# Linear attention with output and query products ahead of the value products, and memory attention with its readout one unit later

**Trace summary.** How to read it: one execution, slowest core, us unless ns; L and a number is a source line. 1 busy time by engine, 2 the same in 40 slices (tenths; PEclk the granted TensorE clock), 3 DMA queues, 4 the chain that set the end, 5 groups by cost and what they waited for, 6 DMA issues and landing times. The chain is left out here.

```text
span 4947.2 us, 74700 instructions
## 1 busy us (share of the span) xinstructions
PE 4205.8 (85%) x25323; PEld 3379.0 (68%) x25324; DVE 2622.0 (53%) x5961; ACT 2039.2 (41%) x5254; POOL 887.2 (18%) x714
## 2 busy tenths in 40 slices
PE   5886999999786874799999999699989998888692
PEld 3554899999564753678777778577767776565671
DVE  5787988987454334444443444433333333676633
ACT  4775666665122431333333333333333332666140
POOL 1002333332000420000000000122222222000145
PEclk9897999999897985899999999899999999899596
DMA  1001000000001001200000000100010000000344
GB/s 60 16 13 41 1 0 0 0 0 1 30 15 39 1 24 47 69 5 5 5 1 5 5 5 5 62 5 9 9 50 10 9 9 18 14 11 7 95 134 127
DMA packets 100239, 119.04 MB, mean 24 GB/s; under 512 B 13776, under 2 KB 81200, under 8 KB 99760
## 3 DMA queue, kind: packets, MB, share of 16 engines
q1 hardware_dynamic: 93152, 97.25, 6.1%
q0 software_dynamic: 6864, 18.75, 1.4%
HBM read 93.03 MB, written 22.94 MB: 23 GB/s over the span
## 5 line engine op out<-in xcount | busy, mean ns | idle before, releaser
L1145 ACT ACTIVATE peer_tab<-peer_sims 128x128 f32<-128x128 f32 x1024 | 305.6, 392 | 0.0
L1152 POOL TENSOR_TENSOR peer_tab<-peer_sims 128x2048 f32<-128x2048 f32 x64 | 244.6, 3842 | 290.0 <-ACT peer_sims L1129 260.8
L1200 DVE SCALAR_TENSOR_TENSOR peer_tab<-peer_tab,peer_th 128x2048 f32<-128x2048 f32 x128 | 294.9, 2346 | 0.3
L1624 DVE COPY mha_ks<-bank 128x512 f32<-128x512 f32 x128 | 88.5, 691 | 353.3 <-PE bank L1589 350.8
L1217 PE MATMUL bank<-ident,peer_tab 128*128 128x128 f32 x2048 | 247.0, 274 | 20.0 <-DVE peer_tab L1200 20.0
L1217 PEld LDWEIGHTS bank<-ident,peer_tab 128*128 128x128 f32 x2048 | 233.7, 142 | 33.6 <-DVE peer_tab L1200 21.2
L1267 PE MATMUL bank<-peer_wd,peer_hh 128*128 128x256 f32 x1024 | 242.1, 380 | 1.8 <-DVE peer_hh L1258 1.8
L1729 PE MATMUL bank<-mha_wo,mha_oT 128*128 128x256 f32 x1024 | 242.1, 379 | 0.0
L1240 PE MATMUL bank<-peer_hT,peer_wg 128*128 128x256 f32 x1024 | 241.9, 379 | 0.0
L643 DVE TENSOR_TENSOR moe2a_b<-moe2a_a,bank 128x512 f32<-128x512 f32 x104 | 71.6, 688 | 296.4 <-PE bank L556 273.2
L631 POOL TENSOR_TENSOR moe2a_hh_lo<-moe2a_hh,moe2a_hh_hi 128x512 fp32r<-128x512 f32 x104 | 141.1, 1356 | 401.4 <-ACT moe2a_hh_hi L622 385.5
(11 more groups left out here) (519 smaller groups left out, 11143.1 us busy)
## 6 DMA issues: line engine op xcount, KB each, us to landing
m_y_rows<-moe_y SPq DMA_DIRECT2D x79, 128.0 KB
att_ctxT<-in_ctxT_dram SPq DMA_DIRECT2D x32, 256.0 KB, 2.6
x<-in_x_dram SPq DMA_DIRECT2D x4, 1024.0 KB, 9.4
lin_ctxT<-in_ctxT_dram SPq DMA_DIRECT2D x16, 256.0 KB, 2.7
mem_ctxT<-in_ctxT_dram SPq DMA_DIRECT2D x16, 256.0 KB, 2.8
mem_ctx<-in_ctx_dram SPq DMA_DIRECT2D x16, 256.0 KB, 2.9
t_scratch<-mha_hTf SPq DMA_DIRECT2D x8, 512.0 KB, 2.7
moe2a_hTf<-t_scratch SPq DMA_DIRECT2D x8, 512.0 KB, 3.6
```

The costliest lines, as they stand in the source:

```text
L1145: i = nc.scalar.activation(tab[g][h][:, b * P:(b + 1) * P], sims[:, g, h, P:2 * P], ACT.Identity, bias=sims[:, g, h, b:b + 1])
L1152: nc.gpsimd.tensor_tensor(out=tab[g][h][:].rearrange("p (a b) -> p a b", b=P), in0=sims[:, g, h, P:2 * P].unsqueeze(1).broadcast_to([P, NB ...
L1200: nc.vector.scalar_tensor_tensor(out=tab[g][h][:], in0=tab[g][h][:], scalar=th[:, g, h:h + 1], in1=tab[g][h][:], op0=ALU.is_ge, op1=ALU.mu ...
L1624: nc.vector.tensor_copy(ks[:, s % 2, :], K[:]).then_inc(ks_ready, 1)
```

**Timings so far.**

| | before |
|---|---|
| median of three runs | 4942.19 us (4939.81 to 4942.88) |
| the profiled execution's own time | 4948.9 us |
| its span | 4947.2 us |
| TensorE busy, mean granted clock | 4205.8 us (85%), 0.915 |
| VectorE, ScalarE, GpSimd busy | 2622.0, 2039.2, 887.2 us |
| linear attention, 1245 to 1530 us of the span | TensorE 231.78, VectorE 154.07, ScalarE 57.03, GpSimd 11.85 us busy; granted clock 0.89 |
| memory attention, 1815 to 1990 us | TensorE 79.14, VectorE 81.91, ScalarE 19.21, GpSimd 14.89 us busy; granted clock 0.54 |

**Computes.**

```python
# layer 1, linear attention: 16 heads of width 16
q = query @ Wq.T
gate = sigmoid(query @ Wg.T + bg)
k, v = split(kv @ Wkv.T, 2, axis=-1)
q, k = feature_map(q), feature_map(k)      # where(x > 0, x + 1, exp(x)), by head
kv_summary = einsum('bhsd,bhse->bhde', k, v)
k_sum = k.sum(axis=-2)
z = 1.0 / (einsum('bhld,bhd->bhl', q, k_sum)[..., None] + 1e-6)
attn = einsum('bhld,bhde->bhle', q, kv_summary) * z
out = (attn * gate) @ Wo.T

# layer 2, memory attention: one head, the context rows are keys and values
scores = einsum('bsd,bmd->bsm', hidden_states, memory_tokens) / sqrt(D)
scores = where(memory_mask[:, None, :], scores, -1e30)
attn = softmax(scores, axis=-1)
readout = einsum('bsm,bmd->bsd', attn, memory_tokens)
out = where(any(memory_mask, axis=-1)[:, None, None], readout, 0)
```

**Modification.** In linear attention the input transposes of unit t+1 go ahead of the output products of unit t-1, and the query products ahead of the value products; ScalarE reads the input bank first and does both exponents ahead of the copy of the values. The banks and their turns stay as they were.

In memory attention the program is written out over all units. TensorE does the scores of unit t, then the readout of unit t-1, the input transposes of unit t+1 and the transposes of unit t's probabilities. VectorE does maximum (t), residual (t-1), statistics (t+2), normalization of the probabilities (t), rows (t+2). The additive mask and the flags of valid rows are made once for the whole stage. The scores are kept with their sign turned, so that the maximum is found as a minimum and enters ScalarE's exponent as its bias, in one instruction for each group; the subtraction on VectorE is gone. There are four pairs of context buffers, and the statistics of the first two units don't wait for the mask's load.

```diff
--- before.py
+++ after.py
@@ -2935,13 +2935,13 @@
                 result_pe(pe, t - 1, g)
         if not is_last(t):
             keys_pe(pe, t + 1, nxt)
+            input_pe(pe, t + 1)
         if not is_first(t):
             for g in range(GU):
                 out_pe(pe, t - 1, g)
         if not is_last(t):
-            input_pe(pe, t + 1)
+            queries_pe(pe, t + 1)
             values_pe(pe, t + 1, nxt)
-            queries_pe(pe, t + 1)
         apply_pe(pe, t, par, 0)
         apply_pe(pe, t, par, 1)
         if not is_last(t):
@@ -2953,10 +2953,10 @@
             for g in range(GU):
                 result_act(act, t - 1, g)
         if not is_last(t):
+            input_act(act, t + 1)
             map_act(act, t + 1, 0)
-            input_act(act, t + 1)
+            map_act(act, t + 1, 1)
             values_act(act, t + 1, nxt)
-            map_act(act, t + 1, 1)
             gate_act(act, t + 1, nxt)
 
     def unit_dve(dve, t, par):
@@ -2996,8 +2996,8 @@
             pe.wait_ge(weights_in, n_in)
             keys_pe(pe, 0, 0)
             input_pe(pe, 0)
+            queries_pe(pe, 0)
             values_pe(pe, 0, 0)
-            queries_pe(pe, 0)
             gate_pe(pe, 0)
             unit_loop(pe, unit_pe)
             for g in range(GU):
@@ -3008,10 +3008,10 @@
         @block.scalar
         def _(act):
             act.wait_ge(weights_in, n_in)
+            input_act(act, 0)
             map_act(act, 0, 0)
-            input_act(act, 0)
+            map_act(act, 0, 1)
             values_act(act, 0, 0)
-            map_act(act, 0, 1)
             gate_act(act, 0, 0)
             unit_loop(act, unit_act)
             for g in range(GU):
@@ -3044,32 +3044,36 @@
     nc, args, bank, x = core.nc, core.args, core.bank, core.x
     st = Stage(core, "mem")
     sb, sem = st.sb, st.sem
-    ctxT = [sb(f"ctxT{i}", [P, C, UNIT]) for i in range(2)]
-    ctx = [sb(f"ctx{i}", [P, GU, D]) for i in range(2)]
+    BUFS = 4
+    ctxT = [sb(f"ctxT{i}", [P, C, UNIT]) for i in range(BUFS)]
+    ctx = [sb(f"ctx{i}", [P, GU, D]) for i in range(BUFS)]
     keep = sb("keep", [P, NG, S], U8)
-    neg, valid = sb("neg", [P, GU, S]), sb("valid", [P, GU])
+    pos, valid = sb("pos", [P, NG, S]), sb("valid", [P, NG])
     xn = sb("xn", [P, GU, D])
     stats, mv = sb("stats", [P, GU, 6]), sb("mv", [P, GU, 2])
     ve, rstd = sb("ve", [P, GU]), sb("rstd", [P, GU])
     hT = sb("hT", [P, C, UNIT])
     pr = sb("pr", [P, GU, S])
-    smax, rsum = sb("smax", [P, GU]), sb("rsum", [P, GU])
+    nmax, rsum = sb("nmax", [P, GU]), sb("rsum", [P, GU])
     pbd = sb("pbd", [P, GU, P])
     pT = sb("pT", [P, UNIT])
 
     weights_in, passed = sem("weights_in"), st.passed()
-    ctx_in = [sem(f"ctx_in{i}") for i in range(2)]
+    ctx_in = [sem(f"ctx_in{i}") for i in range(BUFS)]
     var_ready, rstd_ready, xn_ready, zeroed = sem("var_ready"), sem("rstd_ready"), sem("xn_ready"), sem("zeroed")
-    hT_filled, hT_ready, scored, s_read, shifted, e_ready = (sem(n) for n in ("hT_filled", "hT_ready", "scored", "s_read", "shifted", "e_ready"))
+    masks_made = sem("masks_made")
+    hT_filled, hT_ready, scored, s_read, m_ready, e_ready = (sem(n) for n in ("hT_filled", "hT_ready", "scored", "s_read", "m_ready", "e_ready"))
     p_ready, pT_filled, pT_ready, y_ready, y_used = (sem(n) for n in ("p_ready", "pT_filled", "pT_ready", "y_ready", "y_used"))
-    norm_chain, soft_chain = Chain(sem("norm_chain"), 2), Chain(sem("soft_chain"), 5)
+    norm_chain, soft_chain = Chain(sem("norm_chain"), 2), Chain(sem("soft_chain"), 3)
     FB, SB, TB, YB = bank[0], bank[1], bank[2], bank[3]
 
     def group_x(t, g):
         return x[:, bass.ds(t * (GU * D) + g * D, D)]
 
-    def norm_dve(dve, t):
+    def stats_dve(dve, t):
         norm_chain.begin(t)
+        if t:
+            dve.wait_ge(xn_ready, t)
         for g in range(GU):
             i = nc.vector.bn_stats(stats[:, g, :], group_x(t, g))
         i.then_inc(norm_chain.sem, 1)
@@ -3080,13 +3084,15 @@
         i.then_inc(norm_chain.sem, 1)
         dve.wait_ge(norm_chain.sem, norm_chain.next())
         nc.vector.tensor_scalar(ve[:], mv[:, :, 1], LN_EPS, None, ALU.add).then_inc(var_ready, 1)
+        norm_chain.end()
+
+    def rows_dve(dve, t):
         dve.wait_ge(rstd_ready, t + 1)
         if some(t):
             dve.wait_ge(hT_filled, t)
         for g in range(GU):
             i = nc.vector.tensor_scalar(xn[:, g, :], group_x(t, g), mv[:, g, 0:1], rstd[:, g:g + 1], ALU.subtract, ALU.mult)
         i.then_inc(xn_ready, 1)
-        norm_chain.end()
 
     def norm_pool(pool, t):
         pool.wait_ge(var_ready, t + 1)
@@ -3107,9 +3113,10 @@
             act.wait_ge(scored, t)
         nc.scalar.activation(hT[:].rearrange("p c t -> p (c t)"), FB[:], ACT.Copy).then_inc(hT_ready, 1)
 
-    def scores_pe(pe, t, par):
+    def scores_pe(pe, t):
+        par = t % BUFS
         pe.wait_ge(hT_ready, t + 1)
-        pe.wait_ge(ctx_in[par], (t // 2 + 1) * 32)
+        pe.wait_ge(ctx_in[par], (t // BUFS + 1) * 32)
         if some(t):
             pe.wait_ge(s_read, t)
         for b in range(2 * GU):
@@ -3118,34 +3125,36 @@
                                      ctxT[par][:, c, b * S:(b + 1) * S], start=(c == 0), stop=(c == C - 1))
         i.then_inc(scored, 1)
 
-    def softmax_dve(dve, t):
+    def mask_dve(dve):
+
+        nc.vector.tensor_reduce(out=valid[:], in_=keep[:], axis=AX.X, op=ALU.max)
+        nc.vector.tensor_scalar(pos[:], keep[:], 1.0, -BIG, ALU.subtract, ALU.mult).then_inc(masks_made, 1)
+        dve.wait_ge(masks_made, 1)
+
+    def max_dve(dve, t):
+
         soft_chain.begin(t)
-        kp, wide = keep[:, bass.ds(t * GU, GU), :], [P, GU, S]
-
-        nc.vector.tensor_reduce(out=valid[:], in_=kp, axis=AX.X, op=ALU.max)
-        nc.vector.tensor_scalar(neg[:], kp, 1.0, BIG, ALU.subtract, ALU.mult).then_inc(soft_chain.sem, 1)
-        dve.wait_ge(soft_chain.sem, soft_chain.next())
         dve.wait_ge(scored, t + 1)
-        nc.vector.scalar_tensor_tensor(out=pr[:], in0=SB[:, 0:GU * S].rearrange("p (g k) -> p g k", k=S), scalar=float(D) ** -0.5,
-                                       in1=neg[:], op0=ALU.mult, op1=ALU.add).then_inc(s_read, 1)
+        nc.vector.scalar_tensor_tensor(out=pr[:], in0=SB[:, 0:GU * S].rearrange("p (g k) -> p g k", k=S), scalar=-float(D) ** -0.5,
+                                       in1=pos[:, t * GU:(t + 1) * GU, :], op0=ALU.mult, op1=ALU.add).then_inc(s_read, 1)
         dve.wait_ge(s_read, t + 1)
-        nc.vector.tensor_reduce(out=smax[:], in_=pr[:], axis=AX.X, op=ALU.max).then_inc(soft_chain.sem, 1)
-        dve.wait_ge(soft_chain.sem, soft_chain.next())
-        nc.vector.tensor_tensor(out=pr[:], in0=pr[:], in1=smax[:].unsqueeze(2).broadcast_to(wide), op=ALU.subtract).then_inc(shifted, 1)
+        nc.vector.tensor_reduce(out=nmax[:], in_=pr[:], axis=AX.X, op=ALU.min).then_inc(m_ready, 1)
 
     def exp_act(act, t):
-        act.wait_ge(shifted, t + 1)
-        nc.scalar.activation(pr[:], pr[:], ACT.Exp).then_inc(e_ready, 1)
+        act.wait_ge(m_ready, t + 1)
+        for g in range(GU):
+            i = nc.scalar.activation(pr[:, g, :], pr[:, g, :], ACT.Exp, bias=nmax[:, g:g + 1], scale=-1.0)
+        i.then_inc(e_ready, 1)
 
     def normalize_dve(dve, t):
-        soft_chain.begin(t, 2)
         dve.wait_ge(e_ready, t + 1)
         nc.vector.tensor_reduce(out=rsum[:], in_=pr[:], axis=AX.X, op=ALU.add).then_inc(soft_chain.sem, 1)
         dve.wait_ge(soft_chain.sem, soft_chain.next())
         nc.vector.reciprocal(rsum[:], rsum[:]).then_inc(soft_chain.sem, 1)
         dve.wait_ge(soft_chain.sem, soft_chain.next())
-        nc.vector.tensor_tensor(out=rsum[:], in0=rsum[:], in1=valid[:], op=ALU.mult).then_inc(soft_chain.sem, 1)
+        nc.vector.tensor_tensor(out=rsum[:], in0=rsum[:], in1=valid[:, t * GU:(t + 1) * GU], op=ALU.mult).then_inc(soft_chain.sem, 1)
         dve.wait_ge(soft_chain.sem, soft_chain.next())
+        soft_chain.end()
         if some(t):
             dve.wait_ge(pT_filled, t)
         dve.wait_ge(zeroed, 1)
@@ -3169,7 +3178,8 @@
             act.wait_ge(y_ready, t)
         nc.scalar.activation(pT[:], TB[:, 0:UNIT], ACT.Copy).then_inc(pT_ready, 1)
 
-    def readout_pe(pe, t, par):
+    def readout_pe(pe, t):
+        par = t % BUFS
         pe.wait_ge(pT_ready, t + 1)
         if some(t):
             pe.wait_ge(y_used, t)
@@ -3182,68 +3192,69 @@
         xt = x[:, bass.ds(t * (GU * D), GU * D)]
         nc.vector.tensor_tensor(out=xt, in0=YB[:], in1=xt, op=ALU.add).then_inc(y_used, 1)
 
-    def load_ctx(sp, t, par):
-        if some(t - 1):
-            sp.wait_ge(y_ready, t - 1)
-        sp.sem_inc(passed, 1)
-        sp.dma_start(ctxT[par][:], args["ctxT"].rearrange("(c p) n -> p c n", p=P)[:, :, bass.ds(t * UNIT, UNIT)]).then_inc(ctx_in[par], 16)
-        sp.dma_start(ctx[par][:], args["ctx"].rearrange("(g p) d -> p g d", p=P)[:, bass.ds(t * GU, GU), :]).then_inc(ctx_in[par], 16)
-
-    def unit_pe(pe, t, par):
```

(75 more changed lines are left out.)

**After the run.** Run time went down by 2.3%.

The changed kernel takes 4831.88 us, the median of four runs (4825.63 to 4835.32), against 4942.53 us (4939.81 to 4943.3, four runs) before: 110.7 us less. The ratio is 0.9773, with a 95% interval from 0.9762 to 0.9785.

The account below looks back on a forecast made before the run. It took TensorE's idle time and lowered clock to bound linear attention, and one loop through all engines memory attention: 57 + 38 - 2 = 93 us off 4942, so 4849 us, 8 times in 10 between 4830 and 4876 us.

Parts of the forecast that it names:

- both mechanisms: Linear attention: TensorE's idle time and lowered clock go, 57 us; memory attention: readout a unit later shortens the loop, 38 us.
- TensorE's idle time and low clock in linear attention go, 4.1 us a unit: Linear attention: 2.4 us idle ahead of the value products plus 1.7 us from their lower clock go, at best.
- 3.8 us in each of 15 units, 57 us: Linear attention: gain counted below the 4.1 us at best, as a short wait may stay ahead of the input transposes.
- Memory attention: 9.8 - 3.2 + 0.7 = 7.3 us a unit, 38 us: Memory attention loop: 3.2 us from variance to sum out, 1.18 us scores in for 0.47 us wait; 2.5 us off each unit.
- the scores ahead of the readout: Memory attention: scores, 1.18 us, enter the loop in place of the 0.47 us wait on the turned probabilities.
- That TensorE's clock would stay low: Memory attention: TensorE still idles over 2 us a unit, so its clock was left low in the forecast.
- The mask made once costs 2 us net: Memory attention: one-piece mask costs VectorE a few us before the first maximum, partly regained by earlier statistics; 2 us net.
- The way to the other side: Linear attention: wait ahead of input transposes lowers the whole unit's clock, adding 6.1 us to 15 units, 4998 us; slower 0.02.

**Why the prediction was right, and where its steps missed.**

The prediction was 4849 us, from 4830 to 4876 us; measured were 4831.88 us against 4942.53 us before. The direction and both mechanisms were right, and the gain of 110.7 us was more than the 93 us forecast; the time lies near the lower end of the range.

The main cause is the order of work in the two stages. Linear attention fell from 323.0 to 253.9 us, 69.1 us, and with it alone put back the kernel took 4898.67 us. Memory attention gave 44 us, 36 of them by the order: with only its order put back the kernel took 4869.45 us and a unit 9.30 us instead of 7.04 us.

*TensorE's idle time and low clock in linear attention go, 4.1 us a unit.* Right. TensorE had idled 2.38 us for the keys' bank and run the value products in 3.59 us; after the change it doesn't wait there and takes 1.89 us. That the idle time had lowered the clock was shown on the kernel before: with products of constants in that idle time, the value products took 1.99 us and the stage 24.8 us less, though work was added. The Trainium skill, "TensorE: Matmul & The Clock Gate", Part 1 (The HAM clock gate), says that the engine's clock is set by how busy it has been recently, throttled by default and released by activity; these rows agree, with a granted clock of 0.90 before and 1.00 after in the steady units. The time of the whole kernel with these added products, 4939.17 us, did not fall measurably: in its trace self attention, whose code is the same, took 17.7 us more, and why is open. The changed kernel shows no such loss (1149.9 us there against 1153.2 us before).

*3.8 us in each of 15 units, 57 us.* This step was under-sized; it measured 69.1 us. A unit became 4.4 us shorter (17.2 to 12.8 us). Over all 16 units TensorE's idle time ahead of the value products fell from 38.8 to 0.8 us, and value and query products together from 88.0 to 60.8 us. One wait came in ahead of the input transposes, as foreseen, 0.31 to 0.42 us. What the forecast left out is that TensorE's waits for VectorE of 0.38 us at the result transposes and 0.16 us at the key products went as well, since VectorE no longer waits 4.8 us for the query products. In the unit read that is 2.38 + 1.70 + 0.54 - 0.31 = 4.3 us, 65 us in 15 units. The first unit, not counted in the forecast, became 1.9 us shorter from its key products to its summary (14.1 to 12.2 us). With only the value products put ahead of the query products again, VectorE waited 3.15 us for the queries, TensorE's two small waits came back, and the kernel took 4873.16 us: 41 us of the gain hang on that one pair.

*Memory attention: 9.8 - 3.2 + 0.7 = 7.3 us a unit, 38 us.* The mechanism was right, the size a little low. The 3.2 us from the variance to the sum over the exponents went; the scores ahead of the readout cost 0.57 us instead of 0.7 us (from the start of the turned probabilities to that of the readout 1.73 us after 1.16 us). Units before alternate between 9.8 and 10.0 us, so that their mean is 9.9 us and not the 9.8 us read from one; after, of twelve in the middle of the stage eleven have 7.04 us and one 5.80 us, with part of its TensorE work at the upper clock. From the first transposes of the probabilities to the last the 15 units fell from 145.7 to 100.7 us, 45 us. That TensorE's clock would stay low was right for most of them.

*The mask made once costs 2 us net.* It measured 3.5 us at the head (2.28 + 1.22 us of VectorE), and 2.3 us came back from the earlier start: 1.2 us net.

*The way to the other side*, a clock lowered for the whole unit by the wait ahead of the input transposes, didn't happen: a wait of 0.31 us and, with value products first, one of 1.17 us both left the products behind them at 1.99 us or less for eight.

The forecast took 3.2 us out of the loop of memory attention, by the rows two units ahead and the readout one unit later together. The sum holds, but the two don't add up. With neither of them the kernel took 4869.45 us, with the early rows alone (the readout back in its unit) 4842.25 us, with the later readout alone 4818.44 us, and with both 4831.88 us. So the later readout alone gave 51 us, and the early rows on top of it cost 13 us. VectorE had waited 3.4 us for the readout in every unit, and the later readout ends that by itself (0.2 us a unit are left). The early rows, two units ahead and behind the residual, took away work that would have filled VectorE's wait of 1.1 us for the scores; whether the distance or the place in the unit does this was not tested.

**What to carry to other kernels.**

Ask of each wait on the loop's path which work that doesn't depend on it could stand there, and count what the wait costs twice: its own length, and the lower clock of TensorE's work behind it (1.7 us a unit here in the mean of 16, behind about 2.3 us of idle time; nothing behind 1.17 us, with the value products first again). Two changes of order that each shorten a loop need not add up; try each of the four combinations, since the pair chosen here was 13 us behind its neighbour. A unit's length is best taken over many units, as two lengths can alternate.

**What the runs showed of the hardware.**

- An idle time of about 2.3 us in every unit put TensorE at its lower level for work behind it in all units of before but one (3.59 us against 1.89 us for eight products in the unit read; 1.99 us in the one exception, behind 2.29 us); one of 1.17 us in every unit didn't (1.99 us).
- A reduction over the mask (128 partitions, bytes) took VectorE 0.28 us for 128 elements and 2.28 us for 2048; the scaling of the same bytes 0.22 us and 1.22 us. Sixteen small ones cost 4.5 and 3.5 us, one large one half and a third of that.
- A stage made 24.8 us shorter by filler products didn't show in the median of the kernel: in the profiled execution self attention, untouched, took 1170.9 us instead of 1149.9 to 1155.5 us. The cause is open.
